# A fused eight-stage decoder kernel: the gather, the last index head, the head weights and the projections' norms move

## The chip, the cores and the metric

The kernel is one program on one core of a Trainium2 chip. The metric is the device time of one launch in microseconds (us), lower is better. Five engines work on the core, each through its own list of instructions in order: PE (matrix products and transposes), DVE (vector), ACT (scalar functions and copies), POOL (a second, general vector engine) and SP (which here only issues DMA transfers). They meet through semaphores: an instruction waits until a counter has a value, and others count it up.

## The reference

Six residual blocks on 4 x 256 tokens of width 512, all in float32:

```
x = x + 0.5*ffn0(layernorm(x));  x = x + attn0(layernorm(x));  x = x + 0.5*ffn0(layernorm(x))
x = x + 0.5*ffn1(layernorm(x));  x = x + attn1(layernorm(x));  x = x + 0.5*ffn1(layernorm(x))

ffn0:  y @ W.T + bias + LoRA                        # one 512x512 product after merging
attn0: q_lat = rmsnorm(y @ q_a_w) * q_norm (192);  kv_lat = rmsnorm(..) * kv_norm (64);  k_pe (64, rotated)
       ik = y @ idx_wk (128);  iw = y @ idx_weights (16);  iq = y @ idx_wq (16 heads x 128)
       idx_scores = sum_n iw[n] * relu(iq[n] . ik);  mask = top 128 keys of each query, causal
       32 heads: softmax(q_nope.k_nope + q_pe.k_pe, masked) @ v, then o_w
attn1: 32 query heads, 8 KV heads; keys and values from 16 blocks of a cache (by an index list)
       and from the 1024 tokens themselves, then wo
ffn1:  w1, w2, w3 rounded to NF4 codes in blocks of 64 and scaled back; silu(gate) * up
```

## The kernel before

Tokens are 8 tiles of 128. Every float32 product is done as three passes of a faster 32-bit format: both factors are split into a high part (ACT copies it into that format) and a low part (DVE or POOL subtracts), and PE adds high·high, high·low and low·high (`three`, `passes`, L82 to L95). So nearly each product has a small chain behind it: PE, then ACT's high copy, then the low subtraction.

The program is a row of blocks, written out by hand engine by engine. At a block's end all five engines meet, so the slowest ends it. In order: `setup` (L262, loads X and W, first norms), `ffn0` f0 (L597), `latents` (L946), `indexer` (L1138), `attention0` (L1352), `ffn0` f1, `ffn1` g0, `attention1`, `ffn1` g1.

- **`ffn0` f0** loads the bias (L606) and adds it while PE works. Beside it runs `Projection` (L880): SP loads the projection weights and small tables, ACT and POOL split the weights. The last thing in `Projection.sync` is `gather` (L1907): SP reads the 16 block numbers one at a time, issues two transfers for each (K and V blocks into a DRAM buffer, L1919) and waits for all of them. `attention1` reads that buffer much later.
- **`latents`** transposes and splits 8 tiles, projects each (L989, into `pj`, 464 columns), ACT takes sums of squares. After the last tile one mean, one root (ACT, L1010) and one inverse (`newton`, L247, five short DVE operations) serve all tiles. Then, tile by tile, DVE builds a row `u`: scaling q_lat (twice for its rest), kv_lat into `u` and into `V`, the rotation of k_pe (L1067 to L1074), a copy of ik. PE transposes it (L1001), ACT splits high (UH, IKH), DVE low (UL, IKL, L1045). At the end come V's high and low parts (L1021, L1079).
- **`indexer`** loads, splits (ACT L1264, POOL L1187) and multiplies the weights of the 16 index heads, two in flight. DVE adds each head's relu into `ix_score`. At its end stand the relu and adds of head 15, a scale of the dequantisation on POOL, and the causal selection on POOL (L1213).
- **`attention0`** treats 8 groups of 4 heads. In the first group DVE is taken by the top-128 search (L1094 to L1116), so POOL does the queries' rotation (L1455 to L1475, 8 steps) from ACT's copies. A group: PE absorbs two weight factors into one (`absorb`, L1597 to L1602, 16 small matmuls), ACT and DVE split the result (L1677, L1798), PE projects queries, then 8 units of scores, softmax, transposes and `weigh` (probabilities by values). The next group starts with its absorb. Output products of a group are put into the next one.
- **`Beside`** (L460 to L590) is the rounding to NF4 for `ffn1`'s weights. Its pieces fill free places on DVE, ACT, POOL and PE in `indexer` and `attention0`.

Of the kernel before, what the change touches and what calls it, by code (L numbers as in the profile page):

```python
# [13 lines left out]
F32 = mybir.dt.float32  # L14
# [8 lines left out]
P = 128  # L23
# [238 lines left out]
def setup(c, norm, wh, wl, w_raw):  # L262
# [3 lines left out]
    with ExitStack() as ctx:  # L266
# [4 lines left out]
        summed, w_hi, w_lo = c.sem("su_summed"), c.sem("su_w_hi"), c.sem("su_w_lo")  # L271
        x_loaded = [c.sem(f"su_x{i}") for i in range(HALF)]
        with nc.Block() as block:

            @block.sync
            def _(sp):
# [10 lines left out]
                for i in range(1, HALF):  # L287
                    two(i)

# [14 lines left out]
            def _(dve):  # L304
# [22 lines left out]
                for t in range(HALF, TT):  # L327
                    sums(t)

# [263 lines left out]
def ffn0(c, name, norm, wh, wl, following, beside, resumed=False):  # L593
# [3 lines left out]
    with ExitStack() as ctx:  # L597
        product, biased, added = c.sem(f"{name}_product"), c.sem(f"{name}_biased"), c.sem(f"{name}_added")
        sb = lambda n, s, d=F32: ctx.enter_context(nc.sbuf_tensor(f"{name}_{n}", s, d))
        bias, bias_loaded = sb("bias", [P, D]), c.sem(f"{name}_bias_loaded")  # L600
        job = beside(ctx)
        with nc.Block() as block:

            @block.sync
            def _(sp):
                sp.dma_start(bias[:, :], c.ins["bias"].partition_broadcast(P)).then_inc(bias_loaded, 16)  # L606
                job.sync(sp)
# [29 lines left out]
            def _(dve):  # L637
# [245 lines left out]
class Projection:  # L883
# [13 lines left out]
    def beside(self, ctx):  # L897
        self.gathering = gather(self.c, ctx)
        return self

    def sync(self, sp):
# [7 lines left out]
        self.gathering(sp)  # L909
# [36 lines left out]
def latents(c, norm, spare, projection):  # L946
# [5 lines left out]
    nc = c.nc  # L952
    with ExitStack() as ctx:
# [4 lines left out]
        pj, junk, ss = spare.place("lt_pj", 0, [P, TT, PROJ]), sb("junk", [P, Q_RANK]), sb("ss", [P, 2, TT])  # L958
        tmp, u, rot = sb("tmp", [P, 5, 2 * TT]), sb("u", [P, 2, 512]), sb("rot", [P, 2, 2, ROPE])
        projected, copied, squared, ms_ready, rms_ready, chain = (sem("projected"), sem("copied"), sem("squared"),  # L960
                                                                  sem("ms"), sem("rms"), sem("chain"))
        turned_part, u_ready, u_turned, u_hi, u_lo = sem("part"), sem("u"), sem("u_turned"), sem("u_hi"), sem("u_lo")
        v_base, v_hi, iw_done, k_full = sem("v"), sem("v_hi"), sem("iw"), sem("k_full")
        KV0, KP0, IK0, IW0 = Q_RANK, Q_RANK + KV_RANK, Q_RANK + KV_RANK + ROPE, PROJ - IDX_H
        with nc.Block() as block:

            def sums(act, t):
                bank = c.bank(2 + t % 2)
                act.wait_ge(projected, t + 1)
                nc.scalar.activation(pj[:, t, :], bank[:, 0:PROJ], ACT.Copy).then_inc(copied, 1)  # L970
                if t:
                    act.wait_ge(squared, 2 * t)
                nc.scalar.activation(junk[:, 0:Q_RANK], bank[:, 0:Q_RANK], ACT.Square,
                                     accum_out=ss[:, 0, t:t + 1]).then_inc(squared, 1)
                act.wait_ge(squared, 2 * t + 1)
                nc.scalar.activation(junk[:, 0:KV_RANK], bank[:, KV0:KP0], ACT.Square,
                                     accum_out=ss[:, 1, t:t + 1]).then_inc(squared, 1)

            @block.tensor
            def _(pe):  # L980
# [9 lines left out]

                for t in range(TT):
# [4 lines left out]
                for t in range(TT):  # L996
                    pe.wait_ge(u_ready, t + 1)
                    if t >= 2:
                        pe.wait_ge(u_lo, 2 * t - 2)
                    for k in range(4):  # L1000
                        last = pe.transpose(c.bank(4 + t % 2)[:, k * P:(k + 1) * P], u[:, t % 2, k * P:(k + 1) * P],  # L1001
                                            c.ident[:, :])
                    last.then_inc(u_turned, 1)

            @block.scalar
            def _(act):
                norm.scalar(act, lambda t: sums(act, t - 1) if t else None)
                sums(act, TT - 1)
                act.wait_ge(ms_ready, 1)
                nc.scalar.activation(tmp[:, 1, :], tmp[:, 0, :], ACT.Sqrt).then_inc(rms_ready, 1)  # L1010
                for t in range(TT):
                    act.wait_ge(u_turned, t + 1)
                    bank = c.bank(4 + t % 2)
                    if t % 2 == 0:
                        nc.scalar.activation(c.KF[:, t // 2, :], bank[:, 2 * P:3 * P], ACT.Copy).then_inc(k_full, 1)
                    nc.scalar.activation(c.UH[:, :, t * P:(t + 1) * P],
                                         bank[:, 0:3 * P].rearrange("p (k n) -> p k n", k=3), ACT.Copy
                                         ).then_inc(u_hi, 1)
                    nc.scalar.activation(c.IKH[:, t * P:(t + 1) * P], bank[:, 3 * P:], ACT.Copy).then_inc(u_hi, 1)
                act.wait_ge(v_base, TT + 1)  # L1020
                nc.scalar.activation(c.VH[:, :, :], c.V[:, :, :], ACT.Copy).then_inc(v_hi, 1)  # L1021

            @block.vector
            def _(dve):
                norm.vector(dve)
                nc.vector.memset(c.V[:, :, :], 0.0).then_inc(v_base, 1)
                dve.wait_ge(squared, 2 * TT)
                ms, rms, r0, a, rinv = (tmp[:, i, :] for i in range(5))
                for i, n in enumerate((Q_RANK, KV_RANK)):
                    nc.vector.tensor_scalar(ms[:, i * TT:(i + 1) * TT], ss[:, i, :], 1.0 / n, EPS, ALU.mult, ALU.add  # L1030
                                            ).then_inc(ms_part := c.sem(f"lt_ms{i}"), 1)
                    dve.wait_ge(ms_part, 1)
# [18 lines left out]
                for t in range(TT):  # L1051
                    row, par, x = u[:, t % 2, :], t % 2, pj[:, t, :]
                    if t >= 2:
                        dve.wait_ge(u_turned, t - 1)
# [1651 lines left out]
```

## Time and profile before

| | us |
|---|---|
| median of 3 runs (2566.06 to 2567.48) | 2566.42 |
| profiled execution, its own time | 2568.57 |
| its span | 2566.8 |
| PE busy | 2350.3 (92% of the span) |
| DVE / ACT / POOL busy | 1532.0 / 1203.6 / 864.2 (60 / 47 / 34%) |
| mean granted clock of PE | 0.969 |

The profiled execution is 1.77 us longer than its span (launch and end), and 2.15 us above the median of the runs. Blocks begin at about 22 (f0), 74.5 (latents), 129 (indexer), 276 (attention0) and 972 us (f1). Times in the rows count from the span's start. In a row of the timeline, the bracket at the end gives how long that engine had been idle before the instruction, and what released it; "PEq" and the like are the engines' sequencers, which here means a block's start.

### The profile page before, as it was taken

The numbers are of one execution on the slowest core, as the hardware profiler recorded it, in microseconds if no ns is written. First come the engines' busy times: TensorE is split into PE (matmuls) and PEld (weight loads), VectorE is DVE, ScalarE is ACT, GpSimd is POOL, SyncE is SP. The second block draws the span as 40 slices with busy tenths as digits, with TensorE's granted clock in tenths as the row PEclk, the third lists the DMA queues.
The fourth block names the chain that finished last, engine by engine and source line by source line (L and its number), as shares of the span: only waits on it lengthen the run. The fifth ranks groups of instructions, "written<-read, shape, count | busy, mean of one in ns | idle before, by whom it ended". The sixth has DMA issues, their size and how long they took to land. (4 is left out here: it accounts for less than half of the span.)

```text
span 2566.8 us, 38348 instructions
## 1 busy us (share of the span) xinstructions
PE 2350.3 (92%) x13466; PEld 1948.2 (76%) x13466; DVE 1532.0 (60%) x3006; ACT 1203.6 (47%) x2533; POOL 864.2 (34%) x991
## 2 busy tenths in 40 slices
PE   5589689989988987998999999999999999998999
PEld 3466356667666766886888898989898888987787
DVE  6456867766776667432566666666656566666421
ACT  1345356556665662322554554545454544544311
POOL 1022445443544440012353525353443525321000
PEclk8699899999999998999999999999999999999999
DMA  4022011101111013101001010101001010001200
GB/s 146 17 79 92 17 54 54 50 17 58 50 55 49 22 38 101 39 26 46 5 9 42 9 42 9 42 9 38 13 1 42 9 42 9 9 9 50 87 17 17
DMA packets 63682, 97.66 MB, mean 38 GB/s; under 512 B 6923, under 2 KB 35339, under 8 KB 61963
## 3 DMA queue, kind: packets, MB, share of 16 engines
q1 hardware_dynamic: 53706, 77.45, 9.3%
q10 hardware_dynamic: 9792, 17.83, 2.2%
q8 instruction: 108, 1.77, 0.3%
q14 instruction: 76, 0.61, 0.1%
HBM read 83.46 MB, written 15.99 MB: 39 GB/s over the span
## 5 line engine op out<-in xcount | busy, mean ns | idle before, releaser
L2189 POOL TENSOR_SCALAR a_prob<-a_prob,a_rec 128x768 f32<-128x768 f32 x256 | 232.5, 908 | 587.1 <-DVE a_rec L2459 587.1
L2353 ACT ACTIVATE a_ph<-psum 128x768 fp32r<-128x768 f32 x256 | 207.8, 812 | 430.9 <-PE psum L2230 430.9
L2464 DVE TENSOR_TENSOR a_pl<-psum,a_ph 128x768 fp32r<-128x768 f32 x256 | 245.0, 957 | 116.7 <-ACT a_ph L2353 116.3
L2453 DVE TENSOR_REDUCE a_nmax<-psum 128x1 f32<-128x768 f32 x256 | 244.3, 954 | 55.0 <-PE psum L87 53.8
L87 PE MATMUL psum<-a_ph,a_vh 128*128 128x256 f32 x768 | 234.5, 305 | 10.5 <-DVE a_ol L2470 9.6
L2346 ACT ACTIVATE a_prob<-psum,a_nmax 128x768 f32<-128x768 f32 x256 | 229.7, 897 | 17.7 <-DVE a_nmax L2453 17.5
L87 PE MATMUL psum<-a_ph,a_vl 128*128 128x256 f32 x768 | 216.8, 282 | 0.0
L87 PE MATMUL psum<-a_pl,a_vh 128*128 128x256 f32 x768 | 216.8, 282 | 0.0
L2230 PE MATMUL psum<-ident,a_prob 128*128 128x128 f32 x1536 | 211.0, 273 | 5.4 <-DVE a_pl L2464 2.8
L2230 PEld LDWEIGHTS psum<-ident,a_prob 128*128 128x128 f32 x1536 | 178.7, 140 | 22.9 <-issue 10.7
L87 PE MATMUL psum<-a_kh,a_qh 128*128 128x384 f32 x512 | 173.6, 339 | 1.4 <-DVE a_ql L2478 1.4
L87 PE MATMUL psum<-a_kh,a_ql 128*128 128x384 f32 x512 | 172.7, 337 | 0.0
L87 PE MATMUL psum<-a_kl,a_qh 128*128 128x384 f32 x512 | 172.5, 337 | 0.0
L1988 POOL TENSOR_TENSOR a_rot<-a_raw,a_tables 128x320 f32<-128x320 f32 x128 | 111.8, 897 | 176.9 <-DMA a_raw<-in_group 176.7
L483 ACT ACTIVATE dq_plane_a<-dq_v,dq_sides 128x512 f16<-128x512 f32 x245 | 166.1, 719 | 6.1 <-ACT dq_turned L490 3.4
L87 PE MATMUL psum<-a_woh,a_oh 128*128 128x512 f32 x384 | 155.7, 405 | 10.3 <-DVE a_ql L2478 10.3
L1508 POOL TENSOR_SCALAR a_prob<-a_prob,a_rec 128x128 f32<-128x128 f32 (+1 forms) x256 | 107.3, 438 | 168.4 <-DVE a_rec L1866 168.3
L87 PEld LDWEIGHTS psum<-a_ph,a_vh 128*128 128x128 f32 x768 | 146.2, 190 | 18.3 <-issue 14.3
L2485 DVE TENSOR_TENSOR X<-psum,X 128x512 f32<-128x512 f32 x128 | 88.5, 692 | 106.0 <-PE psum L87 105.6
L87 PE MATMUL psum<-a_wol,a_oh 128*128 128x512 f32 x384 | 151.6, 395 | 0.0
L87 PE MATMUL psum<-a_woh,a_ol 128*128 128x512 f32 x384 | 151.5, 394 | 0.0
L87 PEld LDWEIGHTS psum<-a_pl,a_vh 128*128 128x128 f32 x768 | 146.6, 191 | 1.2
(297 smaller groups left out, 6396.4 us busy)
## 6 DMA issues: line engine op xcount, KB each, us to landing
a_raw<-in_group SPq DMA_DIRECT2D x8, 2048.0 KB, 9.7
a_raw<-in_group SPq DMA_DIRECT2D x8, 1536.0 KB, 7.6
g_wl<-dequantised SPq DMA_DIRECT2D x22, 512.0 KB, 3.6
dq_v<-in_nf ACTq DMA_DIRECT2D x35, 256.0 KB, 2.8
dequantised<-dq_turned ACTq DMA_DIRECT2D x33, 256.0 KB, 2.1
a_raw_o<-in_wo SPq DMA_DIRECT2D x16, 512.0 KB, 3.6
ix_raw<-in_idx_wq SPq DMA_DIRECT2D x16, 256.0 KB, 2.8
g_wl<-dequantised SPq DMA_DIRECT2D x44, 48.0 KB, 2.6
```

Of the source, the lines that this page charges most:

```text
L87: last = pe.matmul(out, w, x, start=start and i == 0, stop=stop and i == n - 1)
L483: dq.c.nc.scalar.activation(dq.plane_a[:, self.a_slot(k), :], dq.v[:, p, :], ACT.Sign, bias=dq.sides[:, s:s + 1], scale=dq.side[s][0]).the ...
L1508: nc.gpsimd.tensor_scalar(x, x, rec[:, u % 2, 2 * h + t:2 * h + t + 1], 1.0, ALU.mult, ALU.mult).then_inc(normed, 1)
L1988: nc.gpsimd.tensor_tensor(rot[:, i, :, :], x[:, :, :, side], table, ALU.mult).then_inc(self.rot_part, 1)
L2189: nc.gpsimd.tensor_scalar(prob[:, v % 2, :], prob[:, v % 2, :], rec[:, v % 2:v % 2 + 1], 1.0, ALU.mult, ALU.mult).then_inc(normed, 1)
L2230: last = pe.transpose(c.psum[:, 4 + k // 3, (k % 3) * P:(k % 3 + 1) * P], prob[:, v % 2, k * P:(k + 1) * P], c.ident[:, :])
L2346: nc.scalar.activation(prob[:, s, :].rearrange("p (a n) -> p a n", a=2), c.psum[:, 2 * s:2 * s + 2, 0:HK], ACT.Exp, bias=nmax[:, s:s + 1], ...
L2353: nc.scalar.activation(key_tiles(ph[:, (v // 2) % 2, :, (v % 2) * P:(v % 2 + 1) * P]), turned_banks, ACT.Copy).then_inc(pt_hi, 1)
L2453: nc.vector.tensor_reduce(nmax[:, s:s + 1], c.psum[:, 2 * s:2 * s + 2, 0:HK], mybir.AxisListType.XY, ALU.max, negate=True).then_inc(maxed, 1)
L2464: nc.vector.tensor_tensor(key_tiles(pl[:, m, :, cols]), turned_banks, f32(key_tiles(ph[:, m, :, cols])), ALU.subtract).then_inc(pt_lo, 1)
L2485: nc.vector.tensor_tensor(c.X[:, t, :], bank, c.X[:, t, :], ALU.add).then_inc(work_read, 1)
```

## The change

Five edits, each in the place where the diff shows it.

1. The bias is loaded once, in `setup`, and kept (`c.bias`). DVE waits for it at the end of `setup`; both `ffn0` blocks lose their load and wait.
2. `gather` leaves `Projection.sync`. SP runs it in `attention0`, after the load of group 1's weights and before that of group 2's.
3. `latents` works by halves. Mean, root and inverse are made twice, for four tiles each. Scaled parts stay in place in `pj`; the rest of q_lat goes to a small buffer `twice`. The rotation is POOL's. Four transposed tiles stand between the projections, four after them. V is cleared by POOL and filled by one ACT copy at the end; its split moves to `indexer`'s start. A class `HeadWeights` holds the index heads' weights; those of heads 0 and 1 are loaded and split in `latents`.
4. `indexer` starts with heads 0 and 1 split. The relu and adds of head 15, the causal selection and one scale and one block-maximum step of the rounding move into `attention0`.
5. In `attention0`'s first group ACT makes two plain copies ahead and then runs swapped, q_high and plain in another order. `absorb(g + 1)` stands ahead of group g's last `weigh`.

```diff
@@ setup
+                sp.dma_start(c.bias[:, :], c.ins["bias"].partition_broadcast(P)).then_inc(bias_loaded, 16)
...
+                dve.wait_ge(bias_loaded, 16)
@@ ffn0
-                sp.dma_start(bias[:, :], c.ins["bias"].partition_broadcast(P)).then_inc(bias_loaded, 16)
-                    dve.wait_ge(bias_loaded, 16)
@@ Projection.sync
-        self.gathering(sp)
@@ latents, POOL
+                pool.sem_inc(weights.lo, 2)
+                nc.gpsimd.memset(c.V[:, :, :], 0.0).then_inc(v_base, 1)
+                for t in range(TT):
+                    par, pe_, r = t % 2, pj[:, t, KP0:IK0], rot[:, t % 2, :, :]
+                    pool.wait_ge(copied, t + 1)
...
+                    nc.gpsimd.tensor_tensor(pe_, r[:, 0, :], r[:, 1, :], ALU.add).then_inc(rotated, 1)
+                for n in range(2):
+                    weights.low(pool, n, n)
@@ latents, PE
+                def turn(t):
+                    pe.wait_ge(scaled, 3 * t + 3)
+                    pe.wait_ge(rotated, t + 1)
+                    if t >= 2:
+                        pe.wait_ge(u_lo, 2 * t - 2)
...
                 for t in range(TT):
                     norm.turn(pe, t)
                     if t:
                         project(t - 1)
+                    if t == TT - 2:
+                        turn(0)
+                        turn(1)
+                turn(2)
+                turn(3)
                 project(TT - 1)
...
+                for t in range(HALF, TT):
+                    turn(t)
@@ latents, ACT
+                sums(TT - 1)
+                root(1)
+                for n in range(2):
+                    weights.high(act, n, 0)
+                for t in range(HALF, TT):
+                    high(t)
+                act.wait_ge(v_base, 1)
+                act.wait_ge(scaled, 3 * TT)
+                nc.scalar.activation(c.V[:, :, 64:128], pj[:, :, KV0:KP0], ACT.Copy).then_inc(v_in, 1)
@@ latents, DVE
+                def after(t):
+                    if t == HALF:
+                        dve.wait_ge(tables, 64)
+                        mean(0)
+                    if t == HALF + 1:
+                        inverse(0)
+                        scale(0)
+                        scale(1)
+                    if t == HALF + 2:
+                        scale(2)
+                        scale(3)
+                norm.vector(dve, after)
+                for t in range(HALF):
+                    low(t)
+                mean(1)
...
+                inverse(1)
+                for t in range(HALF, TT):
+                    scale(t)
+                    if t >= HALF + 2:
+                        low(t - 2)
+                low(TT - 2)
+                low(TT - 1)
@@ indexer
-                w_low(0, 0)
                 beside.pool_scale(pool, 0, 0)
-                w_low(1, 1)
...
-                beside.pool_scale(pool, NF_BESIDE, 1)
-                pool.wait_ge(summed, IDX_H * B + 2 * B)
-                nc.gpsimd.affine_select(out=work[:, :, :], in_=score[:, :, :], compare_op=ALU.is_ge, fill=NEG, ...)
...
-                split_w(0, 0, 0)
-                split_w(1, 1, 0)
+                nc.scalar.activation(c.VH[:, :, :], c.V[:, :, :], ACT.Copy).then_inc(v_hi, 1)
...
-                relu_of(IDX_H - 1, 1)
...
+                nc.vector.tensor_tensor(c.VL[:, :, :], c.V[:, :, :], f32(c.VH[:, :, :]), ALU.subtract).then_inc(v_lo, 1)
...
-                adds(IDX_H - 1, 1)
-                beside.prepare(dve, NF_BESIDE, 1)
@@ attention0, SP
                     opening.load(sp, g)
+                    if g == 1:
+                        gathering(sp)
@@ attention0, POOL's first_queries
+                    topk.select(pool)
+                    beside.pool_scale(pool, 0, 1)
@@ attention0, PE
+                    if first:
+                        absorb(0)
...
+                    if g + 1 < NG0:
+                        absorb(g + 1)
                     weigh(g, NU - 1)
@@ attention0, ACT's first group
+                topk.last_relu(act)
...
+                        plain(0)
+                        plain(1)
+                        for k in range(NQ):
+                            swapped(k)
+                            if k:
+                                q_high(k - 1)
+                            beside.scalar_planes(act, g, product_planes(k) if k < 7 else fill_planes[:2])
+                            if k + 2 < NQ:
+                                plain(k + 2)
@@ attention0, DVE's first group
+                        topk.last_adds(dve)
+                        topk.vector(dve, lambda r: weights() if r == 1 else beside.prepare(dve, g, 1) if r == 0 else
```

SP's list, before, at the end of `ffn0` f0 (L1914 to L1919 are `gather`, with its loop; L602 is the block's end):

```order
L908 DMA lt_sin<-in_key_sin 128x2x64
L1914 DMA ga_idx<-in_block_idx 1x16
L1916 UNCONDITIONAL_BRANCH
L1916 ISA
L1917 TENSOR_LOAD ga_idx
L1917 ISA x2
L1919 ISA
L1919 DMA k_chosen<-in_k_cache 16x2048
L1919 DMA v_chosen<-in_v_cache 16x2048
L1916 REGISTER_ALU
L1916 COMPARE_AND_BRANCH
L602 UNCONDITIONAL_BRANCH
```

and after, in `attention0` (L1211 are the groups' weights, `gather` is L2004 to L2009):

```order
L1211 DMA a_raw<-in_group 128x4096
L2004 DMA ga_idx<-in_block_idx 1x16
L2006 UNCONDITIONAL_BRANCH
L2006 ISA
L2007 TENSOR_LOAD ga_idx
L2007 ISA x2
L2009 ISA
L2009 DMA k_chosen<-in_k_cache 16x2048
L2009 DMA v_chosen<-in_v_cache 16x2048
L2006 REGISTER_ALU
L2006 COMPARE_AND_BRANCH
L1211 DMA a_raw<-in_group 128x4096 x6
```

The loop of 16 now stands between the load of group 1 and the six later ones.

DVE's list in `latents` behind the last projection, before: one tile's work with the low parts of the tile ahead of it.

```order
L1056 SCALAR_TENSOR_TENSOR lt_u<-lt_pj,lt_tmp,lt_qw 128x192
L1058 SCALAR_TENSOR_TENSOR lt_u<-lt_pj,lt_tmp,lt_qw 128x64
L1060 SCALAR_TENSOR_TENSOR lt_u<-lt_pj,lt_tmp,lt_kw 128x64
L1062 SCALAR_TENSOR_TENSOR V<-lt_pj,lt_tmp,lt_kw 128x64
L1067 TENSOR_TENSOR lt_rot<-lt_pj,lt_cos 128x64
L1069 TENSOR_TENSOR lt_rot<-lt_pj,lt_sin 128x2x16 x2
L1071 COPY lt_u<-lt_pj 128x128
L1074 TENSOR_TENSOR lt_u<-lt_rot 128x64
L1045 TENSOR_TENSOR UL<-psum,UH 128x3x128
L1047 TENSOR_TENSOR IKL<-psum,IKH 128x128
```

and after, the same for tile 6:

```order
L1096 SCALAR_TENSOR_TENSOR lt_pj<-lt_pj,lt_tmp,lt_qw 128x128
L1097 SCALAR_TENSOR_TENSOR lt_twice<-lt_pj,lt_tmp,lt_qw 128x128
L1099 SCALAR_TENSOR_TENSOR lt_pj<-lt_pj,lt_tmp,lt_kw 128x64
L1105 TENSOR_TENSOR UL<-psum,UH 128x3x128
L1107 TENSOR_TENSOR IKL<-psum,IKH 128x128
```

Eleven instructions a tile became five; there were eight such tiles behind the last projection, and there are four.

PE's list at the turn from one group to the next, before (L1576 ends a `weigh`, L1601 is `absorb`, the rows behind it are output products):

```order
L87 MATMUL psum<-a_p0h,VH 128x256
L87 MATMUL psum<-a_p0l,VH 128x256
L87 MATMUL psum<-a_p0h,VL 128x256
L1576 MATMUL psum<-a_p,V 128x128
L1601 MATMUL psum<-a_raw 128x64 x8
L87 MATMUL psum<-a_woh,a_oh 128x512
```

and after (`absorb` is L1680, `weigh` ends with L1656):

```order
L1656 MATMUL psum<-a_p,V 128x128
L1680 MATMUL psum<-a_raw 128x64 x8
L87 MATMUL psum<-a_p0h,VH 128x256
L87 MATMUL psum<-a_p0l,VH 128x256
L87 MATMUL psum<-a_p0h,VL 128x256
L1656 MATMUL psum<-a_p,V 128x128
L87 MATMUL psum<-a_p0h,VH 128x256
L87 MATMUL psum<-a_p0l,VH 128x256
L87 MATMUL psum<-a_p0h,VL 128x256
L1656 MATMUL psum<-a_p,V 128x128
L87 MATMUL psum<-a_woh,a_oh 128x512
```

The absorb has passed the two halves of the last `weigh`; the output products follow that `weigh` directly.

## Rows read from the trace of the kernel before

**Rows 1.** Windows, one whole group: window, length, PE, PEld, DVE, ACT, POOL, clock, DMA

```profile
382.10:463.80 81.70, 75.13 (x440) 54.36 (x439) 56.03 (x120) 50.56 (x139) 37.99 (x51) 0.98 0.14 46
```

**Rows 2.** Timeline, end of f0: start, length, engine, line, operation, [idle before]

```profile
54.50 1.27 DVE L177 BATCH_NORM_STATS2 lt_norm_stats<-X 128x6 f32<-128x512 f32 x2
...
74.52 1.94 PE L244 MATMUL psum<-ident,z 128*128 128x128 f32 x8 [21.35 <-PEq L602]
```

**Rows 3.** Line L1919, the gather's issues: ns min/median/max, first and last start

```profile
L1919 SPq DMA_DIRECT2D k_chosen<-in_k_cache x16: 541/544/689, 33.6 to 70.9; - x16
```

**Rows 4.** Timeline, start of `ffn1` g0 after f1

```profile
1005.62 0.38 DVE L183 BATCH_NORM_AGGREGATE g_mv<-g_stats 128x2 f32<-128x6 f32 x4 [0.32 <-PEq L602]
1005.62 1.06 PE L244 MATMUL psum<-ident,z 128*128 128x128 f32 x8 [2.88 <-PEq L602]
```

**Rows 5.** Windows, the first and the second tile's projection in `latents`

```profile
77.00:82.40 5.40, 5.38 (x15) 4.61 (x16) 1.47 (x3) 0.52 (x3) 0.00 (x0) 0.50 0.00 0
82.40:85.30 2.90, 2.90 (x16) 2.57 (x15) 1.37 (x6) 1.33 (x6) 0.00 (x0) 0.93 0.00 0
```

**Rows 6.** Timeline, tail of `latents` and `indexer`'s first head product

```profile
102.49 0.37 PE L87 MATMUL psum<-lt_wh,ZL 128*128 128x464 f32 x1
...
106.12 0.41 DVE L1056 SCALAR_TENSOR_TENSOR lt_u<-lt_pj,lt_tmp,lt_qw 128x192 f32<-128x192 f32 x1
...
119.34 1.12 PE L1001 MATMUL psum<-ident,lt_u 128*128 128x128 f32 x4 [1.20 <-DVE lt_u L1074]
...
120.49 0.49 ACT L1016 ACTIVATE UH<-psum 128x384 fp32r<-128x384 f32 x1 [1.49 <-PE psum L1001]
...
121.51 0.55 DVE L1045 TENSOR_TENSOR UL<-psum,UH 128x384 fp32r<-128x384 f32 x1
...
127.17 1.76 DVE L1079 TENSOR_TENSOR VL<-V,VH 128x1536 fp32r<-128x1536 f32 x1 [0.61 <-ACT VH L1021]
...
135.84 0.80 PE L87 MATMUL psum<-ZH,ix_wh 128*128 128x512 f32 x1 [10.76 <-POOL ix_wl L1187]
```

**Rows 7.** Timeline, POOL's weight split in f0, DVE's small products beside and alone

```profile
31.34 5.06 POOL L920 TENSOR_TENSOR lt_wl<-lt_w,lt_wh 128x464 fp32r<-128x464 f32 x4 [13.93 <-ACT lt_wh L915]
...
33.03 1.11 DVE L254 TENSOR_TENSOR f_tmp<-f_tmp 128x4 f32<-128x4 f32 x1
...
85.20 0.16 DVE L258 TENSOR_TENSOR lt_norm_tmp<-lt_norm_tmp 128x4 f32<-128x4 f32 x1
```

**Rows 8.** Timeline, the start of the top-128 search on DVE

```profile
276.95 0.71 DVE L1101 COPY ix_score<-ix_work 128x1024 f32<-128x1024 f32 x1 [3.22 <-PEq L1170]
```

**Rows 9.** Timeline, first group of `attention0`, POOL, DVE and ACT

```profile
303.73 1.28 POOL L1471 TENSOR_TENSOR a_sw<-a_sw,a_sinq 64x512 f32<-64x512 f32 x1 [1.11 <-ACT a_sw L1690]
...
328.54 1.64 DVE L1116 TENSOR_SCALAR mask<-ix_same 128x1024 bf16<-128x1024 f32 x1
...
336.55 1.23 DVE L1843 TENSOR_TENSOR a_wol<-psum,a_woh 128x1024 fp32r<-128x1024 f32 x1 [2.66 <-ACT a_woh L1721]
...
338.24 1.28 ACT L1732 ACT_TABLE_LOAD   x1
```

**Rows 10.** Timeline, turn from the second group to the third, PE and ACT

```profile
462.58 0.36 PE L87 MATMUL psum<-a_p0h,VH 128*128 128x256 f32 x1 [2.02 <-DVE a_ol L1859]
463.81 1.90 PE L1601 MATMUL psum<-a_raw 128*128 128x64 f32 x16
464.01 0.38 ACT L1741 ACTIVATE a_oh<-psum 128x256 fp32r<-128x256 f32 x1 [3.04 <-PE psum L1576]
465.52 0.48 PE L87 MATMUL psum<-a_woh,a_oh 128*128 128x512 f32 x1
465.75 0.38 ACT L1677 ACTIVATE a_w1h<-psum 128x256 fp32r<-128x256 f32 x1 [1.35 <-PE psum L1601]
...
469.91 0.50 PE L87 MATMUL psum<-UH,a_w1h 128*128 128x512 f32 x1
```

**Rows 11.** Timeline, SP's load of group 1's weights

```profile
330.31 0.36 SPq L1129 DMA_DIRECT2D a_raw<-in_group  x1
```

More of the change, by code:

```diff
@@ L943, in scalar, with latents @@
         pass
-def latents(c, norm, spare, projection):
+def latents(c, norm, spare, projection, weights):
     nc = c.nc
+    HALF = TT // 2
+    KV0, KP0, IK0, IW0 = Q_RANK, Q_RANK + KV_RANK, Q_RANK + KV_RANK + ROPE, PROJ - IDX_H
     with ExitStack() as ctx:
@@ L1023, in _ @@
+                norm.scalar(act, after)
+                high(2)
+                high(3)
+                sums(TT - 1)
+                root(1)
+                for n in range(2):
+                    weights.high(act, n, 0)
[4 more added lines that the diff above has]
+                nc.scalar.activation(c.V[:, :, 64:128], pj[:, :, KV0:KP0], ACT.Copy).then_inc(v_in, 1)
             @block.vector
@@ L1135, in sync, with indexer @@
         self.load(sp, 0)
-def indexer(c, topk, opening):
+def indexer(c, topk, opening, weights):
     nc = c.nc
@@ L1173, in _, with load @@
             def _(sp):
-                def load(n, par, nth, *_):
+                def load(n, par):
                     sp.wait_ge(w_lo, n + 1)
-                    sp.dma_start(raw[:, par, :, :], c.ins["idx_wq"].rearrange("(k p) n -> p k n", p=P)
-                                 [:, :, bass.ds(n * IDX_D, IDX_D)]).then_inc(loaded[par], 16)
-                heads(sp, load)
+                    weights.load(sp, n, par)
+                load(2, 0)
+                load(3, 1)
+                with sp.Fori(1, IDX_H // 4) as i:
+                    for e in range(4):
+                        load(i * 4 + e, e % 2)
                 opening.sync(sp)
@@ L1261, in split_w @@
                 def split_w(n, par, nth):
-                    act.wait_ge(loaded[par], nth * 16 + 16)
                     act.wait_ge(q_done, n + 1)
-                    nc.scalar.activation(wh[:, par, :, :], raw[:, par, :, :], ACT.Copy).then_inc(w_hi, 1)
+                    weights.high(act, par, nth)
                 def q_high(n, par):
@@ L1404, in attention0 @@
         EARLY = 3
+        gathering = gather(c, ctx)
         pe_rows = slice(64, 128)
@@ L1593, in output, with absorb @@
                     passes(pe, out_bank(t), pairs).then_inc(projected, 1)
-                def group(g, first):
+                def absorb(g):
                     pe.wait_ge(loaded, g * 16 + 16)
@@ L1603, in group @@
                     last.then_inc(absorbed, 1)
-                    if not first:
+                def group(g, first):
+                    if first:
+                        absorb(0)
+                    else:
                         for t in range(EARLY):
```

267 lines of the change are left out of this document (134 added, 133 removed).

## The prediction, made before the result was known

> **What bounds the kernel now.** I read the page first: PE is busy for 92% of the span at a mean granted clock of 0.969. So only two kinds of time can go: stretches where PE stands idle, and stretches where it runs at the lower of its clock's two levels. The windows then show where PE is full: in a whole group of `attention0` it works 75.13 of 81.70 us and no other engine over 56.03 [rows 1]. There a change in the order of small steps can only take from the 6.57 us that are left. The timeline shows where PE is empty, and there are few such places, all in the first 340 us: the gap between f0 and `latents` [rows 2], some 33 us behind the last projection of `latents` [rows 6], and the first group of `attention0`, where DVE and POOL lead [rows 9]. The change touches all of them, and the turns between groups [rows 10]. The stages from f1 on stay as they are.
>
> The sum is made against the profiled execution's own 2568.57 us; the median of the runs lies 2.15 us under it, and the forecast is put on the median at the end.
>
> **Bias: 0.** The added load stands last in `setup`, behind X. The wait it takes from DVE was beside PE's products in both blocks, so it gives nothing; if the load landed after `setup`'s other work it would cost its landing alone. I estimate that at under 1 us.
>
> **Gather out of f0: -18.4 us.** DVE's last work in f0 ends at 54.50 + 1.27 = 55.77, and PE's next instruction is at 74.52 [rows 2]. What fills the time between is the gather: 16 rounds, the first issue at 33.6, the last at 70.9, so (70.9 - 33.6) / 15 = 2.49 us a round [rows 3], and the landing of the last. Without it the block ends with DVE. What a block's change costs then is shown where nothing else is late, at g0's start: DVE was idle for 0.32 us [rows 4]. So `latents` starts at 55.77 + 0.32 = 56.09, against 74.52: -18.4. Bounds -17 (POOL's weight split or a table is later than DVE by a little) and -19.5.
>
> In its new place the gather must not make a group's weights late. SP issues group 1's load at 330.31 [rows 11], then gathers for 16 x 2.49 + 3 = 43 us, then goes on to group 2's load, whose first reader is the absorb at 463.81 [rows 10]. There are 133 us between. Nothing waits; cost 0.
>
> **Clock at `latents`' start: -1.2 us.** After that gap the first projection took 5.40 us at a granted clock of 0.50, that is 1.2 GHz; the second 2.90 at 0.93 [rows 5]. The eight transposes ahead took 1.94 [rows 2], where the same eight took 1.06 after an idle time of 2.88 [rows 4]. With the short gap, between nothing and (5.40 - 2.90) + (1.94 - 1.06) = 3.4 us come back, at most 3.6 with the issue around them. The clock may also fall a little later instead, since PE still waits for tiles in this stage; that is why I take a third.
>
> **Work moved between the projections: +3.3 us.** Four tiles' transposes now stand there. Eight cost 1.06 [rows 4], so four tiles of four cost 16 x 0.13 = 2.1. DVE gets an inverse and twelve scalings ahead of normalised rows; a projection's window has DVE busy for 1.37 of 2.90 us [rows 5], so most of them fit, and I estimate 1.2 us of bubbles. Bounds +2 (no bubble) and +6 (each of the four turns waits about 1 us for a low part).
>
> **Tail of `latents`: -19.9 us.** Before: the last projection ends at 102.49 + 0.37 = 102.86, the first head product is at 135.84 [rows 6], 32.98 us. Inside are 3.26 us from there to the first scaling at 106.12 (sums, mean, root, inverse), eight tiles at some 2.32 us (PE's transposes 1.12 and its idle time before them 1.20, which is DVE's list), V's split until 127.17 + 1.76, and some 7 us in which the head weights are loaded, split high and split low. After: 3.26 again; three scalings, 0.72; then two pairs of tiles, since there are two banks and a tile's transposes wait for the low part of the tile two ahead: transposes 1.12, ACT's split 0.8 (0.49 and the rest for ik), two low parts of 0.75 (0.55 and the rest), together 3.42 a pair, 6.84 for two. That is 10.82. Now the port: POOL makes the two weight products, 5.06 / 4 = 1.26 us each, just when DVE makes the inverse. In f0 such a pair is in the trace: beside POOL's split, DVE's product of 4 columns took 1.11 us, alone 0.16 [rows 7]. At most two products, 2.5 us, can be lost; ACT's high copies come before each product, so some of the inverse gets through first. I take 1.9. The tail is 12.7 us, with the block's change 13.0: 32.98 - 13.0 = -19.9. Bounds: -21.8 without any such loss, -17.5 if the low parts also stand one by one.
>
> The page on SBUF of the Trainium skill ("SBUF — State Buffer", section "SBUF: two separate sides") speaks against this edit: DVE and GpSimd share a pair of ports as an exclusive lock, taken for a whole instruction by whichever starts first, when DVE reads two SBUF inputs and GpSimd reads SBUF. The 1.11 beside the 0.16 [rows 7] agrees. By the rule the two products count whole and the last tile's short rotations on POOL block too, an estimate of 1.3 us more: 2519.1 in place of the forecast below; with no lock it would be 2515.9.
>
> **V's split in `indexer`: +0.2 us.** DVE's 1.76 [rows 6] and ACT's copy now stand ahead of the first query's split, which waits for the first head product anyway. Bounds 0 and +1.5.
>
> **Last head and first group: -3.2 us.** Before, the search's copy starts at 276.95 after 3.22 us of idle on DVE [rows 8], in which POOL's scale and selection and the block's change lie. After, relu, adds and selection run inside `attention0` and the block's change lies ahead of them; I estimate the copy at 276.1 in the old time scale, 0.85 earlier, but a block maximum, some 1.2 us, is now inside the search. The mask ends at 330.18 [rows 9] + 0.35. The queries on POOL waited 1.11 us for ACT's copy in a step [rows 9] (so in four of the eight steps, less or more in three others). In the new order ACT's copy is ahead, and with most of these waits gone they end about with the mask. DVE's wait of 2.66 for ACT's `woh` [rows 9] goes, which puts its next operation at 336.55 - 2.66 + 0.35 = 334.24. The subtraction there takes 1.23, two maxima an estimated 0.9, so at 336.37 the exponentials can start; before, they start at 338.24 + 1.28 = 339.52, behind ACT's table load [rows 9], which now falls into ACT's idle time. That is -3.2 (3.15). Bounds +0.35 (DVE's search alone counts) and -4.2.
>
> **Turns between groups: -9.4 us.** At each of the seven turns PE stands for 2.02 us before the last `weigh`, for DVE's low part of the output ahead [rows 10]; the seven waits are equal to 0.01 us. Then it does the absorb, from 463.81 to the output products at 465.52 [rows 10], 1.71 us. Moved into that wait, the absorb fits. What follows gains less than 1.71: ACT's copy of the absorbed weights started at 465.75 after 1.35 us of idle, behind its high copy at 464.01 [rows 10]. It can now start at 464.4, 1.35 earlier, and with it the chain of six copies and DVE's low parts for which the query products at 469.91 wait. PE's three output products come 1.71 earlier. So 1.35 a turn, 7 x 1.35 = 9.45. Bounds -12.0 (7 x 1.71) and 0 (another chain holds the group: units are handed from ACT to DVE to PE at the end of each group).
>
> **Sum.** 0 - 18.4 - 1.2 + 3.3 - 19.9 + 0.2 - 3.2 - 9.4 = -48.6. From 2568.57 that is 2520.0; from the median, 2566.42 - 48.6 = 2517.8 us, the forecast.
>
> **Rivals.** *The turns give nothing.* PE is idle for 6.57 us in a group [rows 1], and if the late step of a group is on the NF4 work or on ACT, a start 1.35 us earlier is waited off inside the group. For it: POOL and ACT also carry that work with due places. Against it: PE is the fullest by far. 2517.8 + 9.4 = 2527.2.
>
> *The front half disappoints.* The clock stays at its low level at the start of `latents` and the first group stays with DVE's search: +1.2 and +3.55, 2522.6.
>
> *All goes better.* No loss at the port (-1.9), all 3.6 of the clock (-2.4), 1.71 at each turn (-2.6): 2510.9.
>
> *Slower.* The gather holds SP in `attention0`. It decides from 133 us less the weights' own landing, taken as 10, so from 123 us on, 7.7 us a round; slower than before only if it lost another 48.6, at 172 us or 10.7 a round. In f0 a round took 2.49 with the DMA engines otherwise nearly idle; in a group they are at a share of 0.14 [rows 1], so a fourfold round is not in sight. Its price at that point: 2566 and above.
>
> *The change doesn't do what it says.* If f0's end were held by something else than the gather, a table or the kept weights, 18.4 us would stay: 2536. Those loads are ahead of the gather on SP's list, so they had landed.
>
> **How the numbers follow.** The forecast 0.58, the better case 0.12, the disappointing front 0.15, the turns for nothing 0.12, held by something else 0.01, slower 0.02. 0.2%, or 5.1 us, is about what a measurement of this kernel can tell from no change; all cases but the last are beyond it, so faster 0.97, same 0.01, slower 0.02. All bounds together at their best give 2507, all at their worst 2540; terms do not all fail together, so the range goes from 2507 to 2530, which takes in the turns for nothing with 3 us of other misses.
>
> **What would show it.** Right: `latents` starts near 56; the first head product comes 13 us after the last projection; DVE's inverse there has products near 1 us; no row of PE before the last `weigh` with 2 us of idle that is not filled by 16 small matmuls; a group of about 80.35 us; SP's load of group 2 well ahead of its absorb. Wrong: groups still 81.7 us long, an idle PE behind the early transposes in `latents`, a first group that starts its exponentials as late after its block's start as before.

## The result and the profile after

The changed kernel takes 2522.80 us (median of 4 runs, 2521.29 to 2524.36) against 2566.69 (four runs of the kernel before; the forecast started from three, 2566.42); the ratio is 0.983, 95% interval 0.9818 to 0.9842, so 40.6 to 46.7 us are gone. The forecast was 2517.8 with a range of 2507 to 2530. Run once more beside other kernels it took 2521.99 (0.9826, 0.9813 to 0.9839).

Its profiled execution has a span of 2522.4 us and took 2524.36. From its page, span's share of each engine (busy us, instructions):

```profile
PE 2343.1 (93%) x13466; PEld 1946.4 (77%) x13466; DVE 1526.5 (61%) x2964; ACT 1205.0 (48%) x2535; POOL 877.7 (35%) x1024
```

PE is busy for 7 us less with the same 13466 instructions (2350.3 before), at a mean granted clock of 0.976 in place of 0.969. The rest of the gain is idle time. The two profiled executions, stretch by stretch. Each stretch goes from one instruction to the next that the table names, so the differences add up to the change of the span, 2566.8 - 2522.4 = 44.4 us:

| stretch, to | before | after | difference | forecast |
|---|---|---|---|---|
| `latents`' first instruction | 74.51 | 55.88 | -18.63 | -18.4 |
| end of the last projection | 28.35 | 30.77 | +2.42 | +2.1 (-1.2, +3.3) |
| first head product | 32.98 | 13.74 | -19.24 | -19.9 |
| first exponential of `attention0` | 203.70 | 200.42 | -3.28 | -3.0 (+0.2, -3.2) |
| last group's first weight copy | 536.34 | 527.28 | -9.06 | -9.4 |
| start of f1 | 96.96 | 96.99 | +0.03 | 0 |
| start of `attention1` | 232.04 | 232.02 | -0.02 | 0 |
| start of g1 | 1163.22 | 1166.69 | +3.47 | 0 |
| end | 198.70 | 198.61 | -0.09 | 0 |

Up to f1 every stretch stands within 0.7 us of its forecast; the surprise is in `attention1`, which the change does not touch.

The timeline at f0's end, the answer to [rows 2]. A row is start, length, engine, line, operation; the bracket is the idle time before and its releaser:

```profile
54.28 1.27 DVE L177 BATCH_NORM_STATS2 lt_norm_stats<-X 128x6 f32<-128x512 f32 x2
55.88 0.38 DVE L183 BATCH_NORM_AGGREGATE lt_norm_mv<-lt_norm_stats 128x2 f32<-128x6 f32 x4 [0.32 <-PEq L603]
55.88 1.94 PE L244 MATMUL psum<-ident,z 128*128 128x128 f32 x8 [2.90 <-PEq L603]
```

DVE now ends the block, and 0.32 us later `latents` begins, as at g0's start [rows 4]. But the eight transposes take 1.94 us, as after the long gap: PE's clock fell although it was idle for 2.90 us only. The windows of the first two projections (length, PE, PEld, DVE, ACT, POOL, clock, DMA share, GB/s), answering [rows 5]:

```profile
58.38:62.83 4.45, 4.45 (x12) 3.80 (x13) 1.45 (x3) 0.17 (x2) 0.00 (x0) 0.55 0.08 25
62.83:65.80 2.97, 2.97 (x17) 2.64 (x16) 0.96 (x4) 1.67 (x6) 1.07 (x4) 1.00 0.00 0
```

The first one ran at 0.55, so only 0.95 of its 5.40 us came back. [rows 4] alone mislead here. After 2.88 us of idle g0's eight transposes kept the high level, but in the kernel before the clock fell 2.2 us after g0's start and stayed low for 10 us:

```profile
1005.62:1007.80 2.18, 1.06 (x8) 0.83 (x8) 1.43 (x7) 1.51 (x4) 0.00 (x0) 1.00 0.44 122
1007.80:1018.00 10.20, 6.46 (x22) 4.83 (x23) 7.78 (x17) 4.80 (x6) 0.00 (x0) 0.50 0.71 199
```

The timeline of `latents`' tail, DVE, POOL and PE, answering [rows 6, 7]:

```profile
86.28 0.37 PE L87 MATMUL psum<-lt_wh,ZL 128*128 128x464 f32 x1
...
88.88 0.17 DVE L254 TENSOR_TENSOR lt_tmp<-lt_tmp 128x8 f32<-128x8 f32 x1
89.01 2.49 POOL L1159 TENSOR_TENSOR ix_wl<-ix_raw,ix_wh 128x512 fp32r<-128x512 f32 x2 [0.53 <-ACT ix_wh L1155]
89.08 1.22 DVE L256 TENSOR_SCALAR lt_tmp<-lt_tmp 128x8 f32<-128x8 f32 x1
90.33 1.18 DVE L258 TENSOR_TENSOR lt_tmp<-lt_tmp 128x8 f32<-128x8 f32 x1
91.55 0.35 DVE L1096 SCALAR_TENSOR_TENSOR lt_pj<-lt_pj,lt_tmp,lt_qw 128x128 f32<-128x128 f32 x1
...
92.42 0.47 PE L1008 MATMUL psum<-ident,lt_pj 128*128 128x128 f32 x1 [5.77 <-DVE lt_pj L1099]
...
100.39 0.76 PE L87 MATMUL psum<-ZH,ix_wh 128*128 128x512 f32 x1 [2.59 <-DVEq L1388]
```

Read it from the top: DVE's product at 88.88 takes 0.17; POOL starts at 89.01; the next two DVE operations take 1.22 and 1.18; DVE's list is free again when POOL has ended.

The first group of `attention0`, POOL, DVE and ACT, answering [rows 9]:

```profile
272.64 1.28 POOL L1551 TENSOR_TENSOR a_sw<-a_sw,a_sinq 64x512 f32<-64x512 f32 x1
...
293.32 1.64 DVE L1198 TENSOR_SCALAR mask<-ix_same 128x1024 bf16<-128x1024 f32 x1
...
297.62 1.23 DVE L1933 TENSOR_TENSOR a_wol<-psum,a_woh 128x1024 fp32r<-128x1024 f32 x1 [0.58 <-ACT a_woh L1810]
...
300.81 0.37 ACT L1821 ACTIVATE a_prob<-psum,a_nmax 128x128 f32<-128x128 f32 x1 [0.22 <-DVE a_nmax L1941]
```

The query step stands without the 1.11 us of idle, DVE waits 0.58 in place of 2.66 for `woh`. The turn from the second group to the third, PE and ACT, answering [rows 10]:

```profile
421.55 1.90 PE L1680 MATMUL psum<-a_raw 128*128 128x64 f32 x16
423.72 0.35 PE L87 MATMUL psum<-a_p0h,VH 128*128 128x256 f32 x1 [0.28 <-DVE a_ol L1949]
...
425.61 0.39 ACT L1763 ACTIVATE a_w1h<-psum 128x256 fp32r<-128x256 f32 x1
...
429.77 0.50 PE L87 MATMUL psum<-UH,a_w1h 128*128 128x512 f32 x1 [0.47 <-DVEq L1894]
```

Of the 2.02 us ahead of the last `weigh` 0.28 are left, and a new wait of 0.47 stands before the query products. One group, answering [rows 1]; and SP's list and the gather, answering [rows 3, 11]:

```profile
341.09:421.55 80.46, 73.63 (x440) 54.08 (x439) 55.97 (x121) 50.60 (x139) 38.07 (x51) 1.00 0.14 46
```

```profile
291.08 0.36 SPq L1211 DMA_DIRECT2D a_raw<-in_group  x1
291.48 0.29 SPq L2004 DMA_DIRECT2D ga_idx<-in_block_idx  x1
...
376.99 0.37 SPq L1211 DMA_DIRECT2D a_raw<-in_group  x1
```

Group 2's load goes out at 376.99, 85.91 us behind group 1's (87.2 before, with nothing between); the gather's last transfer was issued at 337.16, so it did not hold the load. The absorb that reads the load is at 421.55. Last, the stretch of `attention1` where the 3.47 us went:

```profile
2298.30:2308.30 10.00, 8.06 (x36) 7.50 (x36) 1.52 (x3) 1.20 (x2) 1.50 (x2) 0.50 0.01 2
```

### The profile page after: what moved, and what is told of

The parts are those of the page before. It is cut to its first block and busy times, and to the rows that moved or that the text cites. A ratio compares the mean times of both kernels' runs of the same rounds, so it can differ in the third digit from the quotient of the medians.

```text
span 2522.4 us, 38313 instructions
## 1 busy us (share of the span) xinstructions
PE 2343.1 (93%) x13466; PEld 1946.4 (77%) x13466; DVE 1526.5 (61%) x2964; ACT 1205.0 (48%) x2535; POOL 877.7 (35%) x1024
```

## The experiments

Each but the first is an edit of the changed kernel. Runs 1 to 4 stood beside runs of the kernel before with a median of 2567.43, 5 to 8 beside 2566.56, 9 and 10 beside 2567.82.

**1. The gather alone** (the kernel before with this edit).

```diff
-        self.gathering(sp)            # Projection.sync
...
+                    if g == 1:        # attention0's SP, after opening.load(sp, g)
+                        gathering(sp)
```

> The kernel before with the gather alone moved behind the load of group 1's weights. My theory (the gather was the only thing that held f0's end, and its new place is free): f0 ends with DVE, latents start at 55.9, 18.6 us earlier, and the first projection gets about 0.9 us back from the clock; time 2566.7 - 19.5 = 2547.2 us (2546 to 2549). Rival (the gather beside the NF4 loads and group loads costs there what it frees here): a later absorb or longer first two groups, time above 2552.

Measured 2549.08, ratio 0.9925 (0.9909 to 0.9942). In its trace `latents` starts at 57.47 and takes 27.78 us to the last projection's end, where the kernel before took 28.35; from there on each stretch to f1 is that of before within 0.5 us. So the gather's old place cost 17 to 18 us (17.0 at `latents`' start in this profile, 18.4 by the medians), its new one costs nothing, and the clock gave back 0.6 us, not the 0.9 I expected. The time is 0.1 above what I gave: in this profile f0 itself was 1.4 us longer (its clock rose later).

**2. The absorb back at the group's start.**

```diff
-                    if g + 1 < NG0:
-                        absorb(g + 1)
                     weigh(g, NU - 1)
...
-                    if first:
-                        absorb(0)
+                    absorb(g)
```

> The changed kernel with the absorb put back to a group's start, all else kept. My theory (each turn gains by the absorb standing in the 2 us wait ahead of the last weigh): groups of 81.7 us in place of 80.46, seven times 1.27 = 8.9 us more, 2531.7 us (2530 to 2533.5). Rival (the shorter groups come from something else that the changed front shifted): groups stay at 80.5, time within 2 us of 2522.8.

Measured 2532.21 (2531.89 to 2535.24), 9.4 to 10.2 above the changed kernel. The turn (PE's timeline) is again that of [rows 10], to the hundredth, and the groups are 81.7 us long:

```profile
507.92 0.36 PE L87 MATMUL psum<-a_p0h,VH 128*128 128x256 f32 x1 [2.02 <-DVE a_ol L1946]
509.15 1.90 PE L1680 MATMUL psum<-a_raw 128*128 128x64 f32 x16
```

The order on PE's list is the whole cause of the shorter groups; the rival falls.

**3. The weight products after the scalings.**

```diff
+                pool.wait_ge(scaled, 3 * TT)
                 for n in range(2):
                     weights.low(pool, n, n)
```

> The changed kernel with POOL's two weight products of heads 0 and 1 held until DVE has made all scalings of latents, so that they no longer run beside DVE's inverse. My theory (a lock between DVE and POOL stretches two of the inverse's operations from 0.17 to 1.2 us): these operations at 0.17 again, from the last projection's end to the first head product 11.7 in place of 13.74 us, time 2520.7 us. First rival (the products then hold DVE's low parts instead): low parts of 1.2 us or more, the distance stays at 13.7. Second rival (the two operations are slow for another reason): they stay at 1.2.

Measured 2519.13 (2518.99 to 2520.53). DVE's inverse and the first head product in the timeline:

```profile
90.16 0.17 DVE L256 TENSOR_SCALAR lt_tmp<-lt_tmp 128x8 f32<-128x8 f32 x1
90.36 0.17 DVE L258 TENSOR_TENSOR lt_tmp<-lt_tmp 128x8 f32<-128x8 f32 x1
...
99.37 0.77 PE L87 MATMUL psum<-ZH,ix_wh 128*128 128x512 f32 x1 [2.56 <-DVEq L1389]
```

From the last projection's end (87.73) to there it is 11.64, not 13.74: 2.10 us, the two stretched operations and nothing else. The low parts, which now run beside POOL's products, keep their 0.55; one of the two inputs of each is in PSUM. Both rivals fall. How much of the 2.10 the whole kernel keeps is less sure: from `latents`' start to the first exponential it is 244.19 us here, 244.93 and 245.35 in the two profiles of the changed kernel, so 0.7 to 1.2 are left there. The 3.7 us between the medians are not the port's alone (see run 5).

**4. Useless products where PE idles.**

```diff
+                for _ in range(12):   # ffn0, after the last product; 26 and 10 in latents, 19 before the first scores
+                    pe.matmul(c.bank(7), c.ZH[:, 0, 0:P], wh[:, 0, :], start=True, stop=True)
```

> The changed kernel with useless matrix products on PE in its idle places (12 at the end of both ffn0 blocks, 26 ahead of the last four tiles' transposes in latents and 10 behind them, 19 ahead of the first scores), into PSUM banks that nobody reads then. My theory (the granted clock falls to half a little after PE goes idle, and the work behind runs at 1.2 GHz until it rises): 2.3 us back at latents' start, about 1 at the tail's transposes and 1.3 at the first head products, 1.1 at the first scores, some 2 more at g0's start: 2522.8 - 7 = 2516 (2514 to 2519). Rival (the clock there follows something else than PE's idle time, or the products come late): no gain, 2522 or more. What the end of attention1 shows in each of these profiles tells whether its clock falls in every execution of a changed kernel or in some: I expect some.

Measured 2522.24 (2519.59 to 2526.26): no gain, against my 2516. Yet the clock did what I said: 1.00 in the windows from 54 to 64 and from 84 to 92 us, and `latents`' start to the last projection took 28.55 in place of 30.77. What was won there was lost behind it, by my own products first (PE's timeline):

```profile
84.96 5.60 PE L1025 MATMUL psum<-lt_wh,ZH 128*128 128x464 f32 x26
90.97 0.33 PE L1010 MATMUL psum<-ident,lt_pj 128*128 128x128 f32 x1 [0.41 <-DVE lt_pj L1105]
...
95.54 3.11 PE L1025 MATMUL psum<-lt_wh,ZH 128*128 128x464 f32 x10
99.86 0.47 PE L87 MATMUL psum<-ZH,ix_wh 128*128 128x512 f32 x1 [1.20 <-DVEq L1394]
```

The ten at 95.54 ran at the low level and ended after DVE, so they held the block's end; the 19 before the first scores ended 1 us after their release. And full speed at the first head products gave nothing, since from the indexer's start to the search's copy it takes 142.2 us here and 141.1 in the changed kernel; so PE does not seem to lead there. The 2 us at g0's start did not come either: there the clock fell 5.5 us after the start, in the changed kernel 2.2, and g0 took 198.95 us in place of 199.24.

**5. The changed kernel again.** No edit.

> The changed kernel once more, unchanged. Its first profile lost 3.5 us at the end of attention1, where the granted clock fell to 0.50 for 10 us in a stage that the change does not touch; four kernels built from both did not show it. My theory (that fall comes in some executions): attention1 takes 1163 us in this profile and the median falls to 2520 to 2522. Rival (it belongs to the changed kernel): 1166.5 us again, median 2522.8.

Measured 2521.99 (2521.06 to 2525.15), `attention1` 1166.73: the rival's number, and mine for this profile was wrong. Run 9 then showed 1166.75 in a different kernel, and in the other nine profiles, before's among them, it is 1162.9 to 1163.5. So the fall is not the changed kernel's own; it came in 3 of 12 profiles, both of the changed kernel among them. Whether its untraced executions had it is not shown. The same ten microseconds in run 4, whose instructions there are the same, with the same two waits of PE just ahead (0.92 and 0.72 us):

```profile
2298.52:2308.52 10.00, 7.54 (x50) 6.58 (x50) 2.59 (x6) 1.58 (x3) 1.49 (x2) 1.00 0.01 2
```

50 matrix products in place of 36. The end of `attention0` has such a place too: from the last group's weight copy to f1 it is 96.9 to 97.0 us in six profiles and 98.5 in the other six.

**6. Runs 3 and 4 together**, with useless products only at the end of `ffn0` (12) and before the first scores (10).

> The changed kernel with POOL's two weight products held until all scalings are made, 12 useless products at the end of both ffn0 blocks and 10 ahead of the first scores (fewer than the 19 before, which ended 1 us late). My theory (port and clock are two separate losses, of 2.1 us and of 2.3 us at latents' start, and a little at the scores): 2522.8 - 4.5 = 2518.3, or 2516 if attention1's clock does not fall. Rival (what latents gains is waited off in the indexer and the first group): no more than the 2519.1 of the run without the useless products, or above it.

Measured 2518.50 (2517.13 to 2518.91), ratio to the kernel before 0.9813 (0.98 to 0.9826), 3.5 us under the changed kernel run beside it. `latents` keeps the gain now: from its start to the search's copy 181.0 us against 183.7 in run 3. The time is only 0.6 under run 3's; this profile has the longer end of `attention0` (98.5), so by times alone the rival is not refuted.

**7. Head weights split in the indexer again.**

```diff
-                for n in range(2):    # latents: SP's loads, ACT's high and POOL's low parts go
-                    weights.low(pool, n, n)
...
+                load(0, 0)            # indexer
+                load(1, 1)
...
+                w_low(0, 0)
...
```

> The changed kernel with the weights of index heads 0 and 1 loaded and split in the indexer again, as in the kernel before. My theory (they were 7 us of the 33 us behind the last projection, and cost 2.1 us at the port in their new place): first head product about 20 us behind the last projection in place of 13.7, that is 6.9 - 2.1 = 4.8 us more, time 2527.5 us (2525.5 to 2529.5). Rival (the indexer is held by the NF4 chain, so the start of head 0 matters little): within 2 us of the changed kernel.

Measured 2524.54 (2522.02 to 2526.51), half of what I expected. The first head product comes 15.65 us after the last projection, not 20 (ACT's and PE's timeline):

```profile
99.86 0.63 ACT L1146 ACTIVATE ix_wh<-ix_raw 128x512 fp32r<-128x512 f32 x1 [3.33 <-DMA ix_raw<-in_idx_wq]
...
101.88 0.79 PE L87 MATMUL psum<-ZH,ix_wh 128*128 128x512 f32 x1 [6.57 <-POOL ix_wl L1150]
```

ACT waits 3.33 us for the load where it waited 6.67 before. SP issues it 0.29 us ahead of ACT's NF4 loads, before 0.04 us behind them; whether that order is the cause no run shows. And the indexer is 1.2 us shorter from there to the search's copy, perhaps since the NF4 work starts with the block. From `latents`' start to the first exponential it is 246.6 us against 244.9 and 245.4: moving the head weights is worth some 1.5 us, after the 2.1 it pays at the port.

**8. ACT's order in the first group as before.**

```diff
-                        plain(0)
-                        plain(1)
...
+                            plain(k)
+                            if k:
+                                swapped(k - 1)
+                                q_high(k - 1)
```

> The changed kernel with ACT's order in the first group of attention0 as before (plain, swapped, q_high) and all else kept. My theory (the order took about 0.8 us from each of the eight query steps, and both the search and the queries now end near 296): steps of 5.75 us, queries end 5 to 6 us later, exponentials some 4.5 us later, time 2526.5 us (2525 to 2528.5). Rival (DVE's search decides the first group alone): within 1.5 us of the changed kernel.

Measured 2525.12 (2524.29 to 2525.66). POOL waits again (its timeline):

```profile
275.94 1.27 POOL L1551 TENSOR_TENSOR a_sw<-a_sw,a_sinq 64x512 f32<-64x512 f32 x1 [1.12 <-ACT a_sw L1776]
...
281.69 1.27 POOL L1551 TENSOR_TENSOR a_sw<-a_sw,a_sinq 64x512 f32<-64x512 f32 x1 [1.11 <-ACT a_sw L1776]
```

From the first head product to the first exponential it takes 204.85 us, with the order 200.42 and without the whole change 203.70. So the order gives 4.4, and the rest of what changed in this stretch costs 1.15: the last head, which I thought to give 0.85, V's split and the block maximum. The search's copy comes only 0.1 earlier, and the block maximum stands in the search; no run takes one of these parts back alone.

**9. The halves undone**: all eight tiles' transposes behind the last projection, with ACT's and DVE's steps to match.

```diff
-                    if t == TT - 2:
-                        turn(0)
-                        turn(1)
-                turn(2)
-                turn(3)
                 project(TT - 1)
-                for t in range(HALF, TT):
+                for t in range(TT):
                     turn(t)
```

> The changed kernel with the halves undone: all eight tiles' transposes behind the last projection (means, inverses and scalings still twice, scaling in place, POOL's rotation). My theory (halves cost 3.1 us between the projections and save two pairs of tiles, 6.8 us less what overlaps the inverse, behind them): latents' start to the last projection 28.0 in place of 30.9 us, from there to the first head product 17.5 to 20 in place of 13.7, together 1 to 3 us more: 2524 us (2522 to 2526). Rival (the halves carry most of the 19 us of the tail): 2530 or more.

Measured 2523.65 (2521.39 to 2529.69). 29.63 us to the last projection's end, 16.60 from there: 46.23 against 44.51 and 44.66, so the halves bring 1.6 us (2.2 to 2.7 at the first exponential). I had expected 28.0 up to the last projection: the transposes are only 1.3 of the 3.1 us between the projections, the other work there 1.8. Eight tiles behind the projections cost 16.60 here and 32.98 before: the shorter list of DVE, with V's split and the head weights gone and the first four tiles scaled ahead, carried the tail. The two traces part these 16.4 us: DVE's work on the tiles takes 10.6 us (91.84 to 102.47) where it took 20.4 (106.12 to 126.56), V's split behind it is gone (2.4), from DVE's end to the first head product it is 1.1 in place of 6.9, and ahead of the tiles it is 1.6 longer (the port).

**10. Run 6 and 15 useless products ahead of the last four transposes.**

> The run with held weight products and useless products at two places, and 15 more useless products ahead of the last four tiles' transposes. My theory (these transposes run at 1.2 GHz for want of work ahead): the eight rows of them at 0.27 in place of 0.42 us, the tail 10.8 in place of 11.65, 2517.6 us. Rival (the tail is DVE's, PE's clock does not matter there): tail 11.6, time within 0.5 us of 2518.5.

Measured 2518.26 (2515.91 to 2520.17), ratio 0.9807 (0.9794 to 0.9821), by time the same as run 6, as the rival has it. In the trace the mechanism is there, against the rival (PE's timeline):

```profile
88.94 0.33 PE L1011 MATMUL psum<-ident,lt_pj 128*128 128x128 f32 x1 [0.58 <-DVE lt_pj L1104]
89.11 0.27 PE L1012 MATMUL psum<-ident,lt_twice 128*128 128x128 f32 x1
...
95.97 0.77 PE L87 MATMUL psum<-ZH,ix_wh 128*128 128x512 f32 x1 [2.56 <-DVEq L1393]
```

The rows take 0.27 in place of 0.42, and the tail 10.75 in place of 11.65; at the first exponential 0.6 us of it are left (240.61 from `latents`' start, 241.25 in run 6). Runs 6 and 10 are the fastest kernels of this study, below both that it began with.

## Why the prediction was right, and where it was off

- **Bounds.** The largest places where PE stood empty were the right ones, and within the groups the turns. They are not all in the first 340 us, though: before f1 PE is idle for 5.83 us too.
- **Bias, 0.** No run has this edit alone. f0's first aggregate stands at 21.8 to 23.1 us with it, at 22.9 without it (before and run 1).
- **Gather, -18.4.** -18.63; alone, in run 1, -17.0 in a profile whose f0 was 1.4 us longer. The 133 us of room in the new place were not used up.
- **Clock, -1.2.** Too large. The transposes got nothing back, the projection 0.95 in the profile; run 1 as a whole 0.57. PE's 2.90 us of idle at the block's end were enough to lose the level, as run 4 shows by filling them.
- **Between the projections, +3.3.** About 3.1 (30.9 in runs 2, 3 and 5 against 27.8 in run 1), from other parts: the transposes 1.3 where I had 2.1, the rest 1.8 where I had 1.2 (run 9).
- **Tail, -19.9.** -19.24. The port took 2.06 (1.22 + 1.18 - 2 x 0.17), where I had 1.9. What I left out is that the transposes behind an idle PE run at 1.2 GHz: 0.9 us by run 10. My split of the 33 us was off: taken back, the 7 us of the head weights cost 1.9 in the tail and 1.5 in all (run 7).
- **The rule on the port.** The page "SBUF — State Buffer" of the Trainium skill, section "SBUF: two separate sides", has GpSimd and a DVE instruction that reads two SBUF inputs, or runs in a mode that takes both ports, exclude each other for whole instructions, and run 3 agrees (2.10 us). One of the two held operations has a single tensor input; no trace shows its mode. Of the 1.3 us more that I worked out from the rule 0.16 came (2.06 against 1.9): DVE's means and its operations beside the last tile's short rotations kept 0.17 to 0.24 us.
- **First group, -3.0 with V's split.** -3.28, but from other parts: -4.4 by the order, +1.15 by the rest (run 8). That the sum fits is luck.
- **Turns, -9.4.** 1.27 us each where I had 1.35 (80.46 against 81.73): PE is 1.71 earlier, and a wait of 0.47 for DVE's low parts is new. That the stretch gives -9.06 needs two falls of the clock besides, which nearly cancel: the kernel before lost 1.5 us at one turn, and the changed kernel's profile 1.2 in the first group (44.34 us from the first exponential to the next group's weight copy, 43.2 in runs 3 to 10).
- **The largest miss** is at the sentence "The stages from f1 on stay as they are": 3.47 us were lost in `attention1`, more than all other misses together. The forecast and the profile differ by 4.2 us, of which that is 3.5. Nine of the twelve profiles kept `attention1`'s time. Why the clock falls there in one execution and not in another is open; no kernel here that keeps PE busy in that place was run. The median lies 5.0 us above the forecast; what its untraced executions lost, and where, is not shown.

None of the rivals came whole: the turns gave their term, the first group gave its own, and the gather was never waited for. Of the disappointing front half the clock came in part, since it stayed low at `latents`' start and gave back 0.6 to 0.95 us of 1.2. That rival's 2522.6 is nearly the measured time, but by luck: most of what the profile lacks was lost in `attention1`.

## What to carry to other kernels

A transfer that nobody needs soon should not stand ahead of a barrier of all engines; look at what every engine's list does last in a block. When a small engine's work is moved beside another's, check which two share a port: here a free place for POOL's products cost two operations of DVE 1 us each, and one wait got that back at the tail. A step that waits for nothing new belongs into a wait that is already there, and one changed line on PE's list was worth 9 us because it stands in a loop.

## What the runs showed of the hardware

PE's granted clock went to its lower level, 1.2 GHz, after 2.90 us of idle at f0's end, and stayed there for 6 us of work; with useless products in those 2.90 us it stayed at 2.4 GHz (run 4). After 2.88 us of idle at g0's start it fell only 2.2 us into the work and stayed low for 10 us, so the idle time alone does not tell when it falls. In `attention1`'s thin last stretch, where PE waits 0.7 to 1.2 us several times, the same instructions kept the clock in nine profiles and lost it for 10 us in three. Holding the clock up paid 2.4 us at `latents`' start and nothing at the first head products. And beside POOL's products an operation of DVE with a single tensor input and 8 columns was held too (1.22 us, alone 0.17), while DVE's subtractions with one input in PSUM kept their 0.55.
